# Second layer's q, k and values as three passes of split fp32r parts, with a streamed weight chunk

**Trace summary.** The page is one execution under the profiler, slowest core; times in us unless marked ns, Lnnn a source line. Parts: engine busy times, 40 slices in busy tenths (PEclk is TensorE's granted clock), DMA queues, the critical chain, the costliest instruction groups (busy, mean ns, idle before and its releaser), DMA issues.

```text
span 1842.0 us, 36312 instructions
## 1 busy us (share of the span) xinstructions
PE 1742.7 (95%) x14859; PEld 1445.8 (78%) x14859; DVE 1185.5 (64%) x2639; ACT 845.2 (46%) x1853; POOL 389.8 (21%) x276
## 2 busy tenths in 40 slices
PE   8999899899999999999999999999999975699998
PEld 7999788678778877887787788778778863588887
DVE  3444344475856766685677577576756656688888
ACT  3355453354345344434444444454344321377776
POOL 0166200040014004000400310140022004043343
PEclk9999999999999999999999999999999986799999
DMA  8068634433233333334243333423333200000000
GB/s 326 0 255 313 231 141 142 153 114 119 102 148 138 134 113 142 117 115 161 101 152 115 138 121 125 155 106 138 116 116 136 93 9 1 1 19 19 19 21 21
DMA packets 43614, 215.70 MB, mean 117 GB/s; under 512 B 4332, under 2 KB 12232, under 8 KB 22472
## 3 DMA queue, kind: packets, MB, share of 16 engines
q1 hardware_dynamic: 43136, 213.40, 31.9%
q10 hardware_dynamic: 328, 0.18, 0.0%
HBM read 188.01 MB, written 25.56 MB: 116 GB/s over the span
## 4 chain that ended last, share of the span: by engine, by line
PE 69%; DVE 12%; issue 8%; POOL 5%; ACT 3%; DMA 1%; SPq 0%; POOLq 0%; ACTq 0%; DVEq 0%
PE banks L844 25%; PE banks L915 14%; PE banks L898 6%; PE banks L773 4%; PE banks L783 4%; DVE arena L1565 4%; POOL arena L720 2%; PE banks L991 2%; PE banks L939 2%; PE banks L834 2%; PE banks L889 2%; POOL arena L707 1%; PE banks L1016 1%; PE banks L823 1%; PE banks L983 1%
## 5 line engine op out<-in xcount | busy, mean ns | idle before, releaser
L844 PE MATMUL banks<-xm_high,w_ring 128*128 128x512 f32 x1024 | 338.4, 401 | 6.9 <-DVE xm_low L1592 4.2
L1222 ACT ACTIVATE arena<-banks,col 128x512 f32<-128x512 f32 x256 | 173.6, 688 | 262.9 <-PE banks L844 262.7
L844 PEld LDWEIGHTS banks<-xm_high,w_ring 128*128 128x128 f32 x1024 | 193.8, 189 | 53.1 <-ACT arena L1222 5.7
L667 POOL TENSOR_TENSOR rstd<-spread,minus_half 128x4 f32<-128x4 f32 x24 | 24.3, 1011 | 923.7 <-DVE spread L1501 750.2
L844 PE MATMUL banks<-xm_low,w_ring 128*128 128x512 f32 x512 | 201.0, 393 | 0.0
L667 POOL TENSOR_TENSOR rstd<-ss,minus_half 128x32 f32<-128x32 f32 x32 | 172.8, 5427 | 111.0 <-DVE ss L1598 111.0
L915 PE MATMUL banks<-split,w_out 128*128 128x512 f32 x768 | 190.2, 399 | 0.0
L1565 DVE STREAM_TRANSPOSE arena<-arena 32x512 f32<-32x512 f32 x256 | 179.9, 703 | 5.2 <-PE banks L1007 0.5
L1222 ACT ACTIVATE arena<-banks 128x512 f32<-128x512 f32 x176 | 103.5, 593 | 168.7 <-PE banks L844 122.1
L915 PEld LDWEIGHTS banks<-split,w_out 128*128 128x128 f32 x768 | 140.0, 188 | 36.0 <-issue 7.0
L1131 PE MATMUL banks<-arena 128*128 128x128 f32 x1024 | 148.6, 288 | 14.0 <-ACT arena L1395 6.9
(11 more groups left out here) (159 smaller groups left out, 3173.0 us busy)
## 6 DMA issues: line engine op xcount, KB each, us to landing
w_ring<-w_parts SPq DMA_DIRECT2D x128, 1024.0 KB, 5.0
w_out<-w_parts SPq DMA_DIRECT2D x32, 1024.0 KB, 4.8
w_parts<-split SPq DMA_DIRECT2D x40, 512.0 KB, 3.5
arena<-in_L_cond_qkv_w SPq DMA_DIRECT2D x12, 512.0 KB, 11.2
arena<-in_x SPq DMA_DIRECT2D x4, 1024.0 KB, 8.8
out_x<-arena SPq DMA_DIRECT2D x32, 128.0 KB, 1.7
arena<-in_L_cond_out_w SPq DMA_DIRECT2D x1, 2048.0 KB, 9.4
arena<-in_L_cond_ffn_w SPq DMA_DIRECT2D x4, 512.0 KB, 7.4
```

Source lines behind the costliest of these rows:

```text
L667: pool.tensor_tensor(dst, src, minus_half[:, 0:n], ALU.pow).then_inc(dst_ready.sem, 1)
L844: last = mm(ps[:, :], narrow(c, n), wide(c, w), start=((c, n, w) == (0, 0, 0)), stop=((c, n, w) == last_pass))
L1222: act.activation(dst, ps[:, 0:width], func, **kw).then_inc(ring.emptied_sem["act"], 1)
```

**Timings so far.**

| what | value |
| --- | --- |
| time, median of 3 | 1842.45 us (1842.23 to 1844.93) |
| the profiled execution: its time | 1843.78 us |
| the profiled execution: its span | 1842.0 us |
| TensorE matmul busy | 1742.7 us, 95% |
| VectorE busy | 1185.5 us, 64% |
| ScalarE busy | 845.2 us, 46% |
| GpSimd busy | 389.8 us, 21% |
| chain that ended last | PE 69%, DVE 12%, issue 8%, POOL 5%, ACT 3% |
| mean granted clock of TensorE | 0.977 |

**Computes.**

```python
    xn = _rms_norm(x, g_norm) * (1.0 + scale) + shift
    qkv = xn @ W_qkv                     # (.., 256) @ (256, 768)
    q, k, v = ...                        # 16 heads of 16
    q = _rms_norm(q, g_q)
    k = _rms_norm(k, g_k)
    logits = jnp.einsum('bhqd,bhkd->bhqk', q, k) * d ** (-0.5)
    attn = jax.nn.softmax(logits, axis=-1)
    o = jnp.einsum('bhqk,bhkd->bhqd', attn, v)
    return o + o @ W_out
```

**Modification.**

`project2` and `values2` multiply split parts in three passes (high x high, high x low, low x high). ScalarE makes `xm3_high` and VectorE `xm3_low`, in the buffers of the first layer's `xm2`. The weights of q and k come as one more chunk in the ring, split during the GRU; the high and low parts of the values' weights stay in SBUF. The values of two groups are one fill, made inside `project2` and evicted to `v2_tok`; ScalarE later spreads them from there. The squares have a buffer for each group. Two heads of `q_and_k(s, 1)`, instead of one, stand ahead of `project2`. The number of pieces split during the GRU goes from 40 to 43. The cut below leaves out the plumbing of semaphores, loads and views.

```diff
-PIECES = QKV_PIECES + OUT_PIECES + 2 * HALF_PIECES
+QK2_AT = QKV_PIECES + OUT_PIECES + 2 * HALF_PIECES
+V2_AT = QK2_AT + C
+PIECES = V2_AT + 1
...
+def projected2():
+    return [f for j in range(2) for f in (("qk", 2 * j, "act"), ("qk", 2 * j + 1, "act"), ("v", j, "act"))]
...
-        FIRST_SPLIT = T - PIECES // 2
+        FIRST_SPLIT = T - (PIECES + 1) // 2
...
+            PASSES2 = [(c, 0, n) for c in range(C) for n in range(2)] + [(c, 1, 0) for c in range(C)]
+
             def project2(r):
+                w = chunk_of(r + 1, "e", 0)
+                pe.wait_ge(xm3_high_ready.sem, xm3_high_ready.at(r, C))
                 for g in range(G):
+                    at = slice(g * P, (g + 1) * P)
                     ps = begin(ring_of(r), r, "qk", g)
-                    for c in range(C):
-                        last = mm(ps[:, :], xm3[:, c, g * P:(g + 1) * P], w_qkv2[:, c, 0:2 * D], start=(c == 0), stop=(c == C - 1))
+                    for k, (c, low, n) in enumerate(PASSES2):
+                        if low and g == 0:
+                            pe.wait_ge(mod3_ready.sem, mod3_ready.at(r, c + 1))
+                        last = mm(ps[:, :], (xm3_low if low else xm3_high)[:, c, at], w[:, c, n, :], start=(k == 0), stop=(k == len(PASSES2) - 1))
                     last.then_inc(ring_of(r).filled_sem, 1)
+                    if g % 2 == 1:
+                        values2(r, g // 2)
...
-            def values2(r, g):
-                ps = begin(ring_of(r), r, "v", g)
-                for c in range(C):
-                    last = mm(ps[:, 0:D], xm3[:, c, g * P:(g + 1) * P], w_qkv2[:, c, 2 * D:3 * D], start=(c == 0), stop=(c == C - 1))
+            def values2(r, j):
+                ps = begin(ring_of(r), r, "v", j)
+                for g in range(2 * j, 2 * j + 2):
+                    at = slice(g * P, (g + 1) * P)
+                    for k, (c, low, n) in enumerate(PASSES2):
+                        last = mm(ps[:, g % 2 * D:(g % 2 + 1) * D], (xm3_low if low else xm3_high)[:, c, at], w_v2[:, n, c, :],
+                                  start=(k == 0), stop=(k == len(PASSES2) - 1))
                 last.then_inc(ring_of(r).filled_sem, 1)
...
-                q_and_k(s, 1, range(1))
+                q_and_k(s, 1, range(2))
                 if second:
-                    pe.wait_ge(mod3_ready.sem, mod3_ready.at(r, C))
                     project2(r)
-                q_and_k(s, 1, range(1, QUAD))
+                q_and_k(s, 1, range(2, QUAD))
...
                     if second:
                         turn2(r, q)
-                        values2(r, q)
                     attend(s, q)
...
+            def high3(r):
+                for c in range(C):
+                    act.wait_ge(xm3_ready.sem, xm3_ready.at(r, c + 1))
+                    act.activation(xm3_high[:, c, :], xm3[:, c, :], ACT.Copy).then_inc(xm3_high_ready.sem, 1)
+
             def project2(r):
                 for g in range(G):
                     empty(ring_of(r), r, "qk", g, qk2[:, g, :], 512, ACT.Copy)
 
                     ring_of(r).wait_emptied(act, r, "qk", g)
-                    if g > 0:
-                        act.wait_ge(ss2_ready.sem, ss2_ready.at(r, g))
-                    act.activation(qk_sq, qk2[:, g, :], ACT.Square).then_inc(sq_ready.sem, 1)
+                    act.activation(qk_sq[:, g, :], qk2[:, g, :], ACT.Square).then_inc(sq_ready.sem, 1)
+                    if g % 2 == 1:
+                        empty(ring_of(r), r, "v", g // 2, v2_tok[:, g - 1:g + 1, :].rearrange("p g n -> p (g n)"), 512, ACT.Copy)
...
                     if q == 0:
-                        q_and_k(s, 1, range(1))
+                        if second:
+                            high3(r)
+                        q_and_k(s, 1, range(2))
                     exps(prob, (ring1.emptied_sem["dve"], ring1.emptied(s, "s", q)), exp_ready, DH1)
...
-                modulate(ring_of(r), r, "m3", xm3, r, SCALE3, SHIFT3, mod3_ready)
+                modulate(ring_of(r), r, "m3", xm3, r, SCALE3, SHIFT3, xm3_ready)
+                for c in range(C):
+                    dve.wait_ge(xm3_high_ready.sem, xm3_high_ready.at(r, c + 1))
+                    dve.tensor_tensor(xm3_low[:, c, :], xm3[:, c, :], xm3_high[:, c, :].bitcast(F32), ALU.subtract).then_inc(mod3_ready.sem, 1)
```

More of the change, by code:

```diff
@@ L193, in chunk_table @@
         for q in range(1, QUADS):
-            order += [(s, n, q) for n in ("q", "k", "v")]
+            order += [(s, "q", q), (s, "k", q)] + ([(s, "e", 0)] if q == 1 and s > 0 else []) + [(s, "v", q)]
         order += [(s, "f1", 0), (s, "f2", 0)]
@@ L198, in chunk_table @@
         order += [(s, "f1", 1), (s, "f2", 1)]
-    return order
+    return order + [(LOTS, "e", 0)]
 CHUNK_ORDER = chunk_table()
@@ L209, in chunk_piece @@
         return i * UNIT + ("q", "k", "v").index(name) * C
+    if name == "e":
+        return QK2_AT
     return QKV_PIECES + OUT_PIECES + i * HALF_PIECES + (0 if name == "f1" else C)
+def projected2():
+    return [f for j in range(2) for f in (("qk", 2 * j, "act"), ("qk", 2 * j + 1, "act"), ("v", j, "act"))]
 def second_fills():
     fills = [("f", 0, "dve"), ("f", 1, "dve"), ("m3", 0, "dve"), ("m3", 1, "dve")]
-    fills += [("qk", g, "act") for g in range(G)]
+    fills += projected2()
     for g in range(G):
@@ L218, in second_fills @@
             fills += [("w", g - 1, "dve")]
-        fills += [("t", g, "dve"), ("v", g, "act"), ("s", g, "dve"), ("o", g, "act")]
+        fills += [("t", g, "dve"), ("s", g, "dve"), ("o", g, "act")]
     return fills + [("w", G - 1, "dve"), ("xo", 0, "act"), ("xo", 1, "act")]
@@ L225, in last_fills @@
     fills = [("f", 0, "dve"), ("f", 1, "dve"), ("m3", 0, "dve"), ("m3", 1, "dve")]
-    fills += [("qk", g, "act") for g in range(G)] + [("t", 0, "dve"), ("v", 0, "act"), ("s", 0, "dve"), ("t", 1, "dve")]
+    fills += projected2() + [("t", 0, "dve"), ("s", 0, "dve"), ("t", 1, "dve")]
     for g in range(G):
@@ L231, in last_fills @@
         fills += [("w", g, "dve")]
-        if g + 1 < G:
-            fills += [("v", g + 1, "act")]
         if g + 2 < G:
@@ L318, in build @@
         split = sb("split", [P, SLOTS, 2, PIECE], F32R)
-        w_qkv2 = sb("w_qkv2", [P, C, 3 * D])
+        w_v2 = sb("w_v2", [P, 2, C, D], F32R)
         w_out2 = sb("w_out2", [P, C, D])
@@ L345, in build @@
         x_rows = view("x_rows", 0, T * D).rearrange("p (t d) -> p t d", t=T)
-        ada_w = (view("ada_w", 18176, 12 * P), w_qkv2[:, :, :].rearrange("p c n -> p (c n)"))
+        ada_w = (view("ada_w", 18176, 12 * P), view("ada_w1", 16640, 12 * P))
         w_emb = (view("w_emb", 19712, 4 * P), w_out2[:, :, :].rearrange("p c n -> p (c n)"))
@@ L381, in build @@
         xm3 = view("xm3", 1024, 1024).rearrange("p (c n) -> p c n", c=C)
+        v2_tok = view("v2_tok", 1024, 1024).rearrange("p (g n) -> p g n", g=G)
+        xm3_high, xm3_low = xm2_high, xm2_low
         qk2 = view("qk2", 13824, 2048).rearrange("p (g n) -> p g n", g=G)
@@ L384, in build @@
         prob2 = view("prob2", 16384, 512)
-        qk_sq = prob2
+        qk_sq = view("qk_sq", 16896, 2048).rearrange("p (g n) -> p g n", g=G)
         k_wide = view("k_wide", 16896, 2048).rearrange("p (c b h t) -> p c b h t", c=C, b=GB, h=HC)
@@ L450, in build @@
         spread3_ready, rstd3_ready, xn3_ready, mod3_ready = sem("spread3_ready", 1), sem("rstd3_ready", 1), sem("xn3_ready", G), sem("mod3_ready", C)
+        xm3_ready, xm3_high_ready, v_wide_ready = sem("xm3_ready", C), sem("xm3_high_ready", C), sem("v_wide_ready", G)
         exp_ready, probT_ready = sem("exp_ready", QUADS), sem("probT_ready", QUADS)
@@ L481, in build @@
         block = ctx.enter_context(nc.Block())
-        FIRST_SPLIT = T - PIECES // 2
+        FIRST_SPLIT = T - (PIECES + 1) // 2
         def split_at(t):
-            return range(2 * (t - FIRST_SPLIT), 2 * (t - FIRST_SPLIT) + 2) if t >= FIRST_SPLIT else ()
+            return range(2 * (t - FIRST_SPLIT), min(2 * (t - FIRST_SPLIT) + 2, PIECES)) if t >= FIRST_SPLIT else ()
         X_PAIRS = T // 2
@@ L509, in _ @@
             sp.dma_start(w_hh, A["L0_cond_W_hh"].rearrange("(c p) n -> p c n", p=P)).then_inc(gru_in.sem, 16)
+            sp.dma_start(ada_w[0], A["L1_cond_ada_w"][0:P, :]).then_inc(ada_in.sem, 16)
             for c in range(C):
-                sp.dma_start(ada_w[c], A["L1_cond_ada_w"][c * P:(c + 1) * P, :]).then_inc(ada_in.sem, 16)
                 sp.dma_start(w_emb[c], A["L2_cond_W_emb"][c * P:(c + 1) * P, :]).then_inc(emb_in.sem, 16)
@@ L551, in chunk_done @@
                     ring1.wait_filled(sp, s, "v", G * i + G - 1)
+                elif name == "e":
+                    ring_of(s - 1).wait_filled(sp, s - 1, "qk", G - 1)
                 elif name == "f1":
@@ L575, in _ @@
                 piece_out(n)
+            sp.dma_start(ada_w[1], A["L1_cond_ada_w"][P:2 * P, :]).then_inc(ada_in.sem, 16)
             plain_half(3, 0, 1)
+            w2_src = A["L2_cond_W_qkv"].rearrange("(c p) n -> p c n", p=P)
```

(32 more changed lines are left out.)

**Predicted.** TensorE, busy for 95% of the span, was taken as the bound. Of 2.8 us saved a lot 2.4 are given back, 0.4 x 7 = 3 us gained: 1842.45 - 3 + 0.65, about 1840; predicted 1839 us, between 1827 and 1849.

**After the run.** Change in run time: +0.17%.

| | before | after |
| --- | --- | --- |
| median of 15 runs | 1842.23 us (1840.81 to 1844.93) | 1845.60 us (1843.02 to 1848.23) |
| ratio | | 1.0017, 95% interval 1.0009 to 1.0025 |
| the profiled execution: its time | 1843.78 us | 1844.51 us |
| its span | 1842.0 us | 1842.4 us |
| TensorE busy | 1742.7 us | 1729.3 us |

The kernel got slower by 0.17%, though TensorE is busy for 13.4 us less. The lengths of lots are differences of the first starts of `scores` (L889 before, L908 after). The second layer runs in the second to the eighth lot.

The account below looks back on a forecast made before the run.

Parts of the forecast that it names:

- The saving on TensorE: Split passes in `project2` save 1.4 us a lot, and those of the values 0.7 us.
- The old waits: TensorE's waits of 0.37 and 0.35 us in a lot go away with the change.
- The wait for the scores' bank: TensorE's fourth fill ahead of `project2` waits 1.7 us, since the xm3 split delays `shifted`, which empties the bank.
- The wait at the third fill of `project2`: The fill finds its bank full for about 0.7 us, behind the later exponential and its table load.
- The lot alone: The last lot alone gets a copy of 0.65 us into its chain and no gain on it.
- The three more pieces split in the recurrent stage: They are split and sent there but begin two steps earlier; 1 us allowed either way.
- The strongest way to the other side: Late exponential pushes GpSimd's power past `turn2`: 1.5 us wait in seven lots, near 1850 us; slower by over 0.2%: 0.22.
- The sum: Whole kernel: 1842.45 - 3 + 0.65, about 1840 us, with 1839 us predicted.

Follow-up runs that it names:

- both moves: The changed kernel with `shifted` before the low parts and ScalarE's first-scores exponential between the first and second head: 1826.86 us, ratio 0.9906.

**Why the prediction was wrong.**

It forecast 1839 us, slightly faster; the kernel took 1845.6 us, slightly slower (ratio 1.0017). That is inside its range of 1827 to 1849 us, but on the other side of the kernel before. The main cause of the measured outcome is an order of work whose waits cost as much as the passes and the square buffers save. With the same arithmetic, `shifted` ahead of the low parts and the exponential of the first scores between the two heads of q and k, the kernel took 1826.9 us, 0.9906 of the kernel before. The prediction saw the waits of the steady lots, and their sizes nearly right. It missed the wait that the same order makes in the first lot.

- **The saving on TensorE: right.** Forecast were 1.4 us a lot in `project2` and 0.7 us in the values. Of the q and k passes after the change 12 run in 2.74 us (385.62 to 388.36), and the values' passes over half the columns take 0.120 us each, not 0.114: 2.9 us a lot for 2.7. With both moves a steady lot (the fourth to the seventh) is 162.5 us instead of 164.7. The Trainium skill, page "FP8 and Floating Point Precision", section "TensorE Precision Notes", says that a true fp32 product takes four passes; the trace agrees, a product over 512 columns took two instructions of 0.43 us, 3.8 times the 0.228 us of one fp32r pass.
- **The old waits: one over-counted, one under-counted.** The 0.37 us ahead of `project2` was the idle time of the weight load, not of the matmul. The last pass of the first layer stands 0.34 us ahead of the first matmul of `project2` (374.81), where a pass takes 0.23, so only 0.1 us was lost:

```profile
374.47 0.39 PE L844 MATMUL banks<-xm_high,w_ring 128*128 128x512 f32 x1
```

  The other wait, behind `project2`, was 0.35 us of idle time and 0.5 us from start to start. With the four square buffers alone a steady lot became 0.7 us shorter and the kernel took 1837.4 us, against 1842.0 for the kernel before beside it. In all, a forecast gain of 2.8 us a lot was about 2.5.
- **The wait for the scores' bank: right.** The bank of the first scores must be emptied by `shifted` before the fourth fill ahead of `project2`. Forecast 1.7 us, measured 1.5 from start to start (1.30 of idle time). Moving `shifted` ahead of the low parts, and nothing else, made each steady lot 1.4 us shorter (163.4 us).
- **The wait at the third fill of `project2`: right.** Forecast 0.7 us, measured 0.6 from start to start (0.5 of idle time), in all seven lots.
- **What was left out in the steady lots.** `turn2` starts 0.2 us late behind GpSimd's power and the normalising, and `scores2` waits 0.2 us for VectorE in a place that had no wait before. This and the smaller gain take the forecast 0.4 us away. The steady lots became 0.05 to 0.2 us longer. The second, third and eighth lot, up to the last lot alone, became 0.8, 0.3 and 1.0 us shorter, for a reason that was not followed. All seven together gained 1.7 us in the profiled executions, for a forecast of 3.
- **The first lot: the step that failed.** The prediction multiplied by seven and gave the first lot nothing, since no second layer runs in it. But the two heads ahead of the exponential were changed for every lot. Counted from the lot's first scores the exponential came 2.7 us later, `attend` waited 1.91 us, and the lot went from 144.2 to 146.6 us. With the exponential put between the two heads in this lot alone, the lot took 144.4 us and the kernel 1843.3 us against 1845.6; its ratio to before was 1.0005 (0.9995 to 1.0015). This lot's loss is larger than what the seven lots gain together, and without it the change is not clear of noise.
- **The lot alone: right.** `project2` starts 0.7 us later there (1527.12 instead of 1526.38 us, the lot beginning at 1518.02 and 1518.03), behind ScalarE's second high part, for a forecast of 0.65. The whole stage was 0.4 us longer.
- **The three more pieces split in the recurrent stage: no cost seen.** The first scores started 0.7 us earlier than before (224.88 instead of 225.56 us). Over all eight profiles that start scatters from 224.6 to 227.6 us.
- **The strongest way to the other side** (a late exponential pushes the power past `turn2`) was the right mechanism, with the wrong size for this kernel: 0.2 us instead of 1.5. In the kernel before, with its single square buffer, the two heads alone made `turn2` wait 2.15 us and the kernel take 1862.9 us. That the four buffers are what made the difference is likely from the traces, as no square waits for a sum there, but was not tried by itself.
- **The sum.** Its terms add up to about 1840 us; the forecast was 1839, and no term stands for the last microsecond.

What stays open: the two profiled executions differ by only 0.7 us where the medians differ by 3.4. The one of before was 1.6 us above its median and the one of after 1.1 us below. The rest goes with the granted clock. Its mean over an execution had a median of 0.975 in the 15 of the changed kernel and of 0.978 in the 26 of the kernel before that ran beside the experiments. At a mean of 0.977 the changed kernel took 1843.0 and 1844.1 us (two executions) and the kernel before 1843.0 to 1844.9 (six). So at the same clock no difference between the two kernels is seen. Whether the lower clock is the cause of the longer time or goes with it, and why the changed kernel was granted less, is not shown. Part of it may lie in the last lot alone: that stage took 324.4 to 325.5 us in the profiles of the five kernels with the new code there, and 323.1 to 324.1 us in the three with the old.

**What to carry to other kernels.**

When an operation is added to an in-order engine, list what stands behind it in that engine's program and who waits for that. Here 1.5 us on VectorE ahead of an unrelated step kept a PSUM bank full for that much longer, and the engine that sets the pace stood idle for 1.30 us in each of seven lots. The cure was to put the step that frees the bank, or feeds the longer chain, first. And when a reordering is written for one case of a loop, cost it in every case that the same line serves.

Look at idle time by the starts of the matmuls, not by the weight loads', before calling it a gain.

**What the runs showed of the hardware.**

The table load ahead of the exponential took 1.28 us, and the exponential began 0.01 us behind it (load at 230.57, exponential at 231.86). The Trainium skill, page "ScalarE: Activation LUTs", section "What ACT_TABLE_LOAD costs", has the same 1283 ns for the load, and a drain of about 1380 ns beside it; between these two rows of the trace there is no room for one, and from the end of the eviction before (230.56) to the start of the exponential 1.30 us passed.

The last lot alone runs at both clock levels, 1.2 and 2.4 GHz. In the kernel before, the granted clock was 0.50 from 1522 to 1532 us and 1.00 from 1544 to 1546; TensorE had stood idle for 4.97 us up to 1521.79. Over 130 us that hold the end of the lot before and the start of this one, the mean granted clock (last value but two) was 0.74 with `shifted` first:

```profile
1463.00:1593.00 130.00, 83.72 (x514) 61.44 (x513) 81.70 (x159) 34.01 (x76) 27.83 (x9) 0.74 0.01 4
```

and 0.68 with both moves, where TensorE was as busy:

```profile
1455.00:1585.00 130.00, 84.11 (x488) 61.18 (x486) 77.74 (x148) 31.16 (x67) 26.69 (x7) 0.68 0.01 4
```

The code of the last lot alone is the same in both, and it took 324.4 and 325.5 us. The eighth lot ahead of it took 153.4 us with `shifted` first and 156.2 with both moves, though every steady lot is 0.9 us shorter with both moves; from 1460 to 1500 us the mean granted clock was 0.96 in the first and 0.83 in the second. So the last two lots of a single profile are uncertain by more than the change was worth.
